# Three step streams instead of two woven loops in a convolution-attention, mixing and expert kernel

## What was changed

The step strings are replaced by one string ORDER for the whole run, with letters for three streams: f (`full`), m (`mix`) and r (`route`, new, split off `mix`). A class Plan counts from it, at build time, every semaphore value and PSUM slot; mix and route share two slots. The loops are gone: all batches are unrolled. The last step pair of `mix(b)` (the projections U6 and U7, and the last norm) now stands in the next turn, followed there by the next batch's s1, k0 and k1 before the first step of its convolution, and routing of batch b stands among that turn's steps. Batches 0 to 2 are routed in one piece of eight tiles, batch 3 in two of four, after all its mixing steps. The image load of a batch no longer stands behind the stores of the batch before it. Normalized rows lie in the tail of Vw instead of the query buffer, and ScalarE writes all eight of them (before, VectorE wrote four). The scales of the scores are folded into weights, so the row maximum is negated in one instruction, and the group norm has small buffers of its own.

```diff
-WEAVE = "mfmfmfmfmffmmfmfmmfmmfmfmfmmmfmfmmfmmfmfmmfmmfmfmfffmmffmfffmfmffmm"
+ROUTES = [1, 1, 1, 2]
+FIRST = "mfmfmfmmffmfmfmfmmmmffmffmfmfmfmmmmmmfmfmfmmfmffmfmffmmfmfmfffmff"
+TURN = "mmmffmrfrrmfmmffmffmmmmfmfmfmmfmfmfmmmmmmfmfmfmffmfmfmfmffmfmfffmffmfm"
+LAST_TURN = "mrmrmmrmmmmmmmmmmmmmmmmmmmmmmmmmmmmmmmmmmrrrrrr"
+ORDER = "f" * (5 + 3 * NT + 2) + FIRST + TURN + TURN + LAST_TURN
...
-        xr = shared2[:, 0:NT * C].rearrange("p (t c) -> p t c", t=NT)
+        xr = Vw[:, NB - NT:NB, :]
...
+            def load_channels(b):
+                sp.wait_ge(full_done, PLAN.done("f", b - 1, f"T{NT - 1}"))
+                sp.dma_start(xin[:, :, :], x_v[:, b, :, :]).then_inc(x_loaded, 16)
...
             def keep(b):
...
-                sp.dma_start(xs_v[:, at, :, :].rearrange("p o t c -> p (o t) c"), xr).then_inc(rows_stored, 16)
-                sp.wait_ge(rows_stored, b * 32 + 32)
-                sp.sem_inc(rows_kept, 1)
...
+                sp.wait_ge(xr_ready, (b + 1) * NT)
+                sp.dma_start(o_v[:, b, :, :], tb[:, :, 0:C]).then_inc(rows_stored, 16)
+                sp.dma_start(xs_v[:, b, :, :], xr).then_inc(rows_stored, 16)
+
+            load_channels(1)
+            load_tokens(1)
+            for b in range(1, B - 1):
+                load_channels(b + 1)
+                keep(b - 1)
+                load_tokens(b + 1)
+            keep(B - 2)
...
+            def route(b):
+
+                n = NT // ROUTES[b]
+                for j in range(ROUTES[b]):
+                    yield
+                    for s, e, count in PLAN.freed("r", b, f"rk{j}"):
+                        pe.wait_ge(drained_of[s, e], count)
+                    ps = slot("r", b, f"rk{j}")
+                    pe.wait_ge(sel_ready, b + (j + 1))
+                    sel = ohs[:, n * j:n * (j + 1), :].rearrange("p t e -> p (t e)")
+                    pe.matmul(ps[:, 0:n * E], tri[:, :], sel, start=True, stop=True)
+                    pe.matmul(ps[:, 512:512 + n * E], ones[:, :], sel, start=True, stop=True).then_inc(route_done, 1)
+                    yield
+                    yield
...
-                act.wait_ge(rows_kept, b + 1)
...
-                    link(dve.tensor_reduce(smx[:, i:i + 1], ps[:, :], AX.X, ALU.max))
-                    dve.tensor_scalar(sms[:, i:i + 1], smx[:, i:i + 1], -SC0, None, ALU.mult).then_inc(smax_ready, 1)
+                    dve.tensor_reduce(sms[:, i:i + 1], ps[:, :], AX.X, ALU.max, negate=True).then_inc(smax_ready, 1)
...
+                    if b > 0 and j == 2:
+                        dve.wait_ge(rows_stored, b * 32)
...
+                for j in range(ROUTES[b]):
+                    choose(j)
+                    yield
+                    weigh(j)
+                    yield
+                    enter(j)
+                    if j == ROUTES[b] - 1:
+                        link(dve.tensor_copy(taken[:, :], base[:, NT, :]))
+                    yield
...
-            with dve.Fori(0, B - 1) as b:
-                weave(full(b + 1), mix(b))
-            alone(mix(B - 1))
+            for _ in steps:
+                pass
```

More of the change, by code:

```diff
@@ L58, with full_steps @@
 FIELDS = 4 + PARTS
-def full_jobs():
-    jobs = [("gm", "D"), ("gv", "D"), ("g0", "AD"), ("g1", "AD"), ("v0", "AD"), ("v1", "AD"), ("S0", "A"), ("S1", "A")]
+def full_steps(b):
+    steps = [["gm"], ["gv"], ["g0", "g1"], ["v0", "v1"], ["S0", "S1"]]
     for i in range(NT):
[L65 to L77, removed]
+        steps += [[f"T{i}"], [f"S{i + 2}"] if i + 2 < NT else [], [f"O{i}"]]
+    return steps + [["X0"], ["X1"]]
@@ L85, in mix_jobs @@
-    jobs += [("a2t0", "A"), ("gl0", "D"), ("lt1", "D"), ("a2t1", "A"), ("gl1", "D")]
-    return jobs + [(f"U{t}", "D") for t in range(NT)] + [("rk0", "D"), ("rk1", "D")]
-SLOTS = 2
[L92 to L115, removed]
@@ L118 @@
-FULL, MIX = Jobs(full_jobs()), Jobs(mix_jobs())
-FULL_STEPS, MIX_STEPS, TAIL = 5 + 3 * NT + 2, 5 + NB + NB // 2 + 7, 7
-WEAVE = "mfmfmfmfmffmmfmfmmfmmfmfmfmmmfmfmmfmmfmfmmfmmfmfmfffmmffmfffmfmffmm"
[L122 to L133, removed]
+            steps.append([f"LP{i // 2}"])
@@ new lines, in mix_steps, with route_steps @@
+    steps += [["a2t0", "gl0"], ["lt1", "a2t1", "gl1"]]
+    return steps + [[f"U{t}", f"U{t + 1}"] for t in range(0, NT, 2)] + [[]]
+def route_steps(b):
+    return [step for j in range(ROUTES[b]) for step in ([], [f"rk{j}"], [])]
+ROUTES = [1, 1, 1, 2]
+STREAMS = {"f": full_steps, "m": mix_steps, "r": route_steps}
+DRAINED_BY = {"g": "AD", "v": "AD", "S": "A", "T": "AD", "O": "D", "gm": "D", "gv": "D", "X0": "A", "X1": "D",
+              "s": "A", "k": "A", "q": "A", "w": "D", "t": "AD", "ax": "D", "L": "D", "sm": "D", "kv": "D", "qk": "D", "vm": "D",
+              "gg": "D", "a": "D", "lt": "D", "LT": "A", "LP": "AD", "a2t": "A", "gl": "D", "U": "D", "rk": "D"}
@@ new lines, with drainers, __init__, done @@
+TAIL = 7
+FIRST = "mfmfmfmmffmfmfmfmmmmffmffmfmfmfmmmmmmfmfmfmmfmffmfmffmmfmfmfffmff"
+TURN = "mmmffmrfrrmfmmffmffmmmmfmfmfmmfmfmfmmmmmmfmfmfmffmfmfmfmffmfmfffmffmfm"
+LAST_TURN = "mrmrmmrmmmmmmmmmmmmmmmmmmmmmmmmmmmmmmmmmmrrrrrr"
+ORDER = "f" * (5 + 3 * NT + 2) + FIRST + TURN + TURN + LAST_TURN
+def drainers(name):
+    for n in (3, 2, 1):
+        if name[:n] in DRAINED_BY:
+            return DRAINED_BY[name[:n]]
+class Plan:
+    def __init__(self, order):
+        coming = {s: [(b, step) for b in range(B) for step in steps(b)] for s, steps in STREAMS.items()}
+        self.at, self.drain, self.slots, self.before = {}, {}, {}, {}
+        placed = {"f": [], "m": []}
+        seen = {s: 0 for s in STREAMS}
+        count = {(s, e): 0 for s in STREAMS for e in "AD"}
+        for s in order:
+            b, step = coming[s].pop(0)
+            group = placed["f" if s == "f" else "m"]
+            for name in step:
+                seen[s] += 1
+                self.at[s, b, name] = seen[s]
+                for e in drainers(name):
+                    count[s, e] += 1
+                    self.drain[s, b, e, name] = count[s, e]
+                self.slots[s, b, name] = len(group) % SLOTS + (0 if s == "f" else SLOTS)
+                self.before[s, b, name] = group[-SLOTS] if len(group) >= SLOTS else None
+                group.append((s, b, name))
+        assert not any(coming.values()), {s: len(left) for s, left in coming.items()}
+    def done(self, s, b, name):
+        return self.at[s, b, name]
+    def drained(self, s, b, e, name):
+        return self.drain[s, b, e, name]
+    def freed(self, s, b, name):
+        if self.before[s, b, name] is None:
+            return []
+        t, c, other = self.before[s, b, name]
+        return [(t, e, self.drain[t, c, e, other]) for e in drainers(other)]
@@ L136, in constants, with woven, batches, upto @@
+SLOTS = 2
+LAST = 13
+PLAN = Plan(ORDER)
+def woven(**streams):
+    def batches(stage):
+        for b in range(B):
+            yield from stage(b)
+    left = {s: batches(stage) for s, stage in streams.items()}
+    for s in ORDER:
+        next(left[s])
+        yield s
+def upto(steps, n):
+    for _ in range(n):
+        next(steps)
 def constants():
@@ L239, in build @@
                  for s in ("full", "mix", "last")}
+        norms["gn"] = tuple(sb(f"{n}_gn", [P] + more, stack=s1) for n, more in
+                            (("st", [2 * CC, 6]), ("mv", [CC, 2]), ("vr", [CC]), ("nt", [CC]), ("rs", [CC]), ("nm", [CC])))
         gme = sb("gme", [P, 2, CC], stack=s1)
@@ L415, in head_block, with slot @@
             return v[:, :, :, h // 2, h % 2, :]
[L417 to L423, removed]
+        def slot(s, b, name):
+            return psums[PLAN.slots[s, b, name]]
         def chunks(name):
@@ L542, in norm @@
                     pool.tensor_tensor(Ls[:, k], Ls[:, k], lrc[:, k].unsqueeze(2).to_broadcast([P, PAIRS, KB]), ALU.mult).then_inc(lp_ready, 1)
-                for _ in range(4):
+                for _ in range(3):
                     yield
+                pool.wait_ge(xn_act, b * XN_ACT + XN_ACT)
+                pool.wait_ge(xn_dve, b * (NT - XN_ACT) + (NT - XN_ACT))
+                if b > 0:
+                    pool.wait_ge(rows_stored, b * 32)
+                pool.tensor_tensor(tb[:, :, 0:C], xb[:, :, :], outb[:, :].unsqueeze(1).to_broadcast([P, NT, C]), ALU.add).then_inc(tb_biased, 1)
+                yield
                 for i in range(4):
@@ L558, in mix @@
                         yield
-                for _ in range(TAIL - 1):
+                for _ in range(TAIL):
                     yield
[L562 to L571, removed]
+            def route(b):
[3 more added lines that the diff above has]
+                    yield
+                    pool.wait_ge(entries_ready, b + (j + 1))
+                    pool.sem_inc(held, 1)
+                    for t in range(n * j, n * (j + 1)):
+                        for s in range(TOPK):
+                            pool.indirect_dma_start(out=lists, out_offset=bass.IndirectOffsetOnAxis(ap=posi[:, t, s:s + 1], axis=0),
```

(175 more changed lines are left out.)

190 lines of the change are left out of this document (75 added, 115 removed).

## What the kernel has to compute

```python
# L0: group norm, full attention over 1024 tokens, residual
h = group_norm(x); q, k, v = hf @ wq.T + bq, hf @ wk.T + bk, hf @ wv.T + bv
o = softmax(q @ k.T * 256 ** -0.5) @ v @ wo.T + bo
x = x + o
# L1 on layer-normed tokens: banded local attention (|i - j| <= 16, 8 heads of 32) and
# attention through 16 global tokens; each layer-normed, joined, projected; residual
t = t + lin(concat[ln(local), ln(glob)], out_w)
# L1 ffn on layer-normed tokens: top 2 of 8 experts by gate logits, softmax weights
h = silu(x @ W[e]) * (x @ V[e]);  y = y + gw[..., e] * (h @ W2[e])
t = t + y
```

## Baseline

| | |
|---|---|
| time, median of 3 runs | 1680.77 us (1676.01 to 1680.82) |
| profiled execution: its own time, its span | 1678.18 us, 1676.4 us |
| PE busy | 1425.9 us (85%) |
| DVE busy | 835.4 us (50%) |
| POOL busy | 583.1 us (35%) |
| ACT busy | 438.5 us (26%) |
| mean granted TensorE clock | 0.923 |
| chain that ended last | PE 64%, DVE 13%, issue 6%, DMA 6%, POOL 3%, ACT 2% |

### Profiler output for the unedited kernel

One profiled execution on the slowest core, in us unless ns is written; L12 is line 12 of the kernel. 1 busy time (PEld: TensorE's weight loads), 2 busy tenths in 40 slices (PEclk: granted clock), 3 DMA queues, 4 the chain that ended last, 5 costly groups with the idle time before them and its releaser, 6 DMA issues.

```text
span 1676.4 us, 29744 instructions
## 1 busy us (share of the span) xinstructions
PE 1425.9 (85%) x8556; PEld 1206.8 (72%) x8557; DVE 835.4 (50%) x2342; ACT 438.5 (26%) x774; POOL 583.1 (35%) x397
## 2 busy tenths in 40 slices
PE   5979898579998398996785179999989999999997
PEld 5766788437887177883674168888877888888886
DVE  4544567835677446776378523333333333333333
ACT  1313243122332123331141022222222222222221
POOL 1002131141310412303246365225777775552211
PEclk9979899879899798998897589999999999999999
DMA  6000000040000300002200424111333324121111
GB/s 183 1 26 26 1 2 1 1 102 1 1 1 1 87 16 1 1 1 50 77 1 1 97 62 108 30 26 28 101 94 101 100 33 110 23 32 28 29 17 17
DMA packets 63020, 67.69 MB, mean 40 GB/s; under 512 B 20928, under 2 KB 55232, under 8 KB 62880
## 3 DMA queue, kind: packets, MB, share of 16 engines
q1 hardware_dynamic: 36992, 47.50, 9.7%
q0 software_dynamic: 15680, 18.69, 6.9%
q10 hardware_dynamic: 10224, 0.08, 0.3%
HBM read 48.22 MB, written 18.30 MB: 40 GB/s over the span
## 4 chain that ended last, share of the span: by engine, by line
PE 64%; DVE 13%; issue 6%; DMA 6%; POOL 3%; ACT 2%; POOLq 1%; DVEq 0%; SPq 0%; ACTq 0%
PE ps L657 38%; PE ps L911 3%; PE ps L1063 3%; DMA normed_rows<-shared 3%; PE ps L765 2%; PE ps L774 2%; POOL WS L585 2%; PE ps L729 2%; PE ps L733 1%; PE ps L730 1%; PE ps L815 1%; PE ps L718 1%; DVE shared L1494 1%; PE ps L803 1%; PE ps L1040 1%
## 5 line engine op out<-in xcount | busy, mean ns | idle before, releaser
L657 PE MATMUL ps<-WS,XTh 128*128 x1136 | 390.4, 404 | 9.5 <-POOL WS L589 8.3
L1872 DVE TENSOR_TENSOR HB<-SA,ps 128x512 f32<-128x512 f32 x142 | 97.7, 688 | 397.8 <-ACT SA L1271 397.8
L657 PEld LDWEIGHTS ps<-WS,XTh 128*128 128x128 f32 x1136 | 215.9, 190 | 56.2 <-issue 10.7
L657 PE MATMUL ps<-WS,HTh 128*128 x1136 | 238.2, 294 | 0.3 <-issue 0.3
L657 PE MATMUL ps<-WS,XTl 128*128 x568 | 226.0, 398 | 0.0
L1271 ACT ACTIVATE SA<-ps 128x512 f32<-128x512 f32 x142 | 84.9, 598 | 433.1 <-PE ps L657 433.1
L621 POOL DMA_INDIRECT out_tokens<-YB,YI x71 | 113.3, 1595 | 208.5 <-DVE YB L1882 150.0
L657 PEld LDWEIGHTS ps<-WS,HTh 128*128 128x128 f32 x1136 | 185.3, 190 | 0.5 <-issue 0.5
L537 POOL TENSOR_TENSOR shared<-shared,lmx 128x384 f32<-128x384 f32 x64 | 52.9, 826 | 315.8 <-DVE lmx L1498 315.1
L657 PE MATMUL ps<-WS,HTl 128*128 x568 | 160.2, 282 | 0.0
L567 POOL DMA_INDIRECT expert_lists<-ent,posi x64 | 62.4, 975 | 215.5 <-DVEq L1699 197.5
(11 more groups left out here) (305 smaller groups left out, 2663.0 us busy)
## 6 DMA issues: line engine op xcount, KB each, us to landing
raw<-in_W SPq DMA_DIRECT2D x16, 1024.0 KB, 8.9
raw<-in_V SPq DMA_DIRECT2D x8, 1024.0 KB, 8.5
xin<-in_x SPq DMA_DIRECT2D x4, 1024.0 KB, 5.7
xb<-in_xtok SPq DMA_DIRECT2D x4, 1024.0 KB, 5.6
out_tokens<-tb SPq DMA_DIRECT2D x4, 1024.0 KB, 8.1
normed_rows<-shared SPq DMA_DIRECT2D x4, 1024.0 KB, 13.5
EN<-expert_lists ACTq DMA_DIRECT2D x71, 1.0 KB, 1.7
XB<-normed_rows,EN POOLq DMA_INDIRECT x71, 2.8
```

What stands on the lines that cost most here:

```text
L657: mm = pe.matmul(to, left[l], right[r], start=(k == 0 and n == 0), stop=(k == last and n == 2))
L1872: dve.tensor_tensor(HB[:, h, :], SA[:, h, :], psums[h][:, 512:1024], ALU.mult).then_inc(hb_done, 1)
```

## On the chip

The kernel now needs 6.5% less time.

The changed kernel took 1570.18 us (median of 4 runs, 1568.71 to 1571.18) against 1680.8 us of the kernel before: a ratio of 0.9347 (95% interval 0.9327 to 0.9367), about 110 us faster. The profiled execution has a span of 1567.3 us, 109.1 us less than before, and the mean granted clock rose from 0.923 to 0.952.

A forecast was written before the change was run, and what follows sets the result against it. TensorE sets the pace but is held up at three seams between batches. Gains of 21 + 21 + 14 us at the seams less 2 us in the tail make 54 us: 1627 us, between 1602 and 1656.

The forecast's parts named there:

- The way and the mechanism: First two seams: store, image load and routing hold TensorE; waits for masks, statistics and loop return, 25.9 us each, could go.
- The give-back at the seams: First two seams: group-norm chain starts behind the last combines and attention maximum, estimated 5 us given back per seam.
- The 3 us for routing that competes for VectorE: First two seams: moved routing work now competes for VectorE, about 3 us given back per seam.
- The clock: First two seams: a higher TensorE clock should return about 3 us at each.
- The work outside the seams: Stretches between the seams: no term in the forecast's sum, which covers only three seams and the last batch's tail.
- The third seam and the tail: Third seam, 20 us not busy, gives 14 us; last batch's routing, begun after all combines, costs 2 us.
- The loss from routing after all combines: Last batch: routing stays and now begins after all combines, 2 us added.
- The way in which it could have ended slower: Rank matmul holds TensorE 11 us per seam, blocking convolution; tail grows 10 us; 1690 us; chance of slower 0.04.

## Looking back

### Why the forecast of a faster kernel was right and its size half of what was measured

**Main cause.** The kernel got about 110 us faster (ratio 0.9347) above all because TensorE hardly waits any more at the two seams between convolutions: it is idle for 5.6 and 5.8 us there instead of 26.1 and 26.8 us, and the seams went from 60.3 and 60.4 us to 26.2 and 28.0 us. Before, the seam was one line of work: last combine, routing on VectorE, rows, store, image load, statistics. In the changed kernel the image is there before the seam begins, and routing stands among the steps of the next convolution. With the image load put back behind the finished stores the changed kernel lost 19 thousandths of the old time (31 us), with routing put back at the seam 13 (22 us), with both 26 (44 us), two fifths of the gain of 65. The early load alone, in the kernel before, gave 18 us. A second cause is the order of steps: the new order alone gave the kernel before 23 us, nearly all of it outside the seams. With less idle time the granted clock rose as well (0.923 to 0.952), and TensorE was busy for 1392.9 us instead of 1425.9 us.

**The way and the mechanism: right.** The forecast named store, load and routing as what holds TensorE at the seam, and TensorE's waits for masks (10.9 us), statistics (10.5 us) and the loop's return (4.5 us) as what could go, 25.9 us a seam. All three are gone there, and the idle time of the two seams fell by 20.4 and 21.1 us.

**The give-back at the seams: the size near, the reason not.** The forecast took 5 us a seam off again because the group-norm chain of the next image would start later. What TensorE still stands idle in the first seam is 5.6 us, but by luck: 0.9 us of it waits for the group norm and 1.1 us for the last combines, while 3.5 us wait until ScalarE drains the next mixing's first scores. That drain stands behind the eight normalized rows that ScalarE now writes (start us, us):

```profile
308.46 4.04 ACT L1259 ACTIVATE Vw<-tb,nm_last,rs_last 128x256 f32<-128x256 f32 x8 [9.40 <-DVEq L1667]
312.40 1.09 ACT L1204 ACTIVATE shared<-ps,sms 128x1024 f32<-128x1024 f32 x1
```

The 3 us for routing that competes for VectorE do not show: behind the seams TensorE's idle time fell too, by 6.2 and 8.6 us. The group-norm chain did not start later. From the last combine to the statistics of the next image it took 36.9 us before (320.2 to 357.1) and 10.6 us after (303.9 to 314.5), with the attention maximum and the row norm in that line. The chain from the statistics to the first copy of the normalized image grew shorter too, from 17.1 to 9.8 us, since the two group-norm matmuls no longer have 9.4 us of query projections between them. TensorE in the kernel before, first seam:

```profile
360.10 0.59 PE L673 MATMUL ps<-mv_full,gavg 128*128 128x2 f32 x2 [10.49 <-DVE mv_full L1369]
360.55 9.67 PE L765 MATMUL ps<-xnT,lqT 128*128 128x512 f32 x16
370.06 0.28 PE L677 MATMUL ps<-gvv,gavg 128*128 128x2 f32 x2
```

and in the changed kernel, where the line before them is a key projection and the projections of the queries follow:

```profile
318.87 0.28 PE L700 MATMUL ps<-mv_gn,gavg 128*128 128x2 f32 x2
320.08 0.35 PE L704 MATMUL ps<-gvv,gavg 128*128 128x2 f32 x2 [0.93 <-DVE gvv L1399]
320.30 6.25 PE L792 MATMUL ps<-xnT,lqT 128*128 128x512 f32 x14
```

TensorE took them in the order of its program, so the 9.67 us stood in front of a matmul of 0.28 us for which VectorE sat idle for 8.90 us; in the changed kernel VectorE waits 0.54 us for it.

**The clock: the failed term of the sum, 6 us forecast, some 30 us measured.** The forecast counted 3 us a seam for a higher clock. TensorE's busy time fell by 33.0 us over the whole execution, with 12 small rank matmuls less of 8556 (in the second turn four less are 1.1 us); the rest is the clock, which falls to 1.2 of its 2.4 GHz after TensorE has stood idle: the first seam's granted clock rose from 0.72 to 0.93, and with the load or routing put back it was 0.78 and 0.79. By the clock records of the two traces TensorE was busy at the lower level for 145.7 us before and 85.0 us after; as a matmul of 512 columns takes 0.59 us at the upper level and up to 1.20 us at the lower, half of the difference, 30 us, came back (an estimate). The second turn alone has 15.4 us less busy time, of which some 4 us are 16 matmuls that stand in a later window or are gone, and the third 10.1 us. The lower level also reaches behind the seam: in the stretch behind the first one the granted clock was 0.93 before and 0.97 after. The Trainium skill says in "TensorE: Matmul & The Clock Gate", section "What's actually happening", that the default state is throttled and that activity releases the throttle; the traces agree, with 0.72 in the seam that was 43% idle and 0.93 in the one that was 21% idle.

**The work outside the seams: put at nothing, 21 us measured.** The forecast's sum has terms for the seams and the last batch's tail only; the stretches between stand in it at nothing, with no reason given. TensorE's idle time in them fell by 6.4, 6.2 and 8.6 us in the three turns. The new order of steps alone, in the kernel before, took 4.7 us of idle time out of the first turn's stretch (18.9 to 14.2) and gave 23 us in all. The first turn, which has no seam of this kind ahead of it, gave 11.2 us in the changed kernel and nothing in the forecast.

So the forecast has 48 us of idle time and 6 us of clock, 54 us in all; measured are 76.1 us of idle time (41.5 in the two seams, 21 in the stretches outside them, 13.5 from the last convolution to the expert stage) and 33.0 us of busy time.

**The third seam and the tail: right in sum, by luck.** Forecast were 14 us gained and 2 us lost, 12 in all; measured are 13.0 us. Up to the last combine the stretch is 10.5 us shorter. The loss from routing after all combines is there, and larger: from the last combine to the last scatter it takes 33.6 us now (817.1 to 850.7) and took 28.2 us before (925.2 to 953.4). What stands behind the scatter is 7.9 us shorter, which the forecast did not have. The chain of waits at the end of this stretch, before and after (start us, us, what):

```profile
953.36 4.69 DMA expert_lists<-ent,posi
959.38 9.13 DMA EN<-expert_lists
969.50 2.81 DMA XB<-normed_rows,EN
```

```profile
850.66 4.68 DMA expert_lists<-ent,posi
856.29 1.75 DMA EN<-expert_lists
858.99 2.79 DMA XB<-normed_rows,EN
```

The load of the first tile's list entries (EN) took 9.13 us beside three weight loads of 1 MB each. SyncE issued these at 954.5 us, behind the last rows' store for which it had waited; they landed between 962.7 and 968.3 us. In the changed kernel nothing waits for that store there: they were issued at 827.6 us and had landed by 852.2 us, ahead of the list load. Of the eight kernels profiled, the four whose SyncE waits for that store had a list load of 4.1 to 9.1 us with these weights under way, the four whose SyncE does not one of 1.7 to 1.8 us with the weights landed; the weights' place alone was not tried.

**The way in which it could have ended slower did not come.** A rank matmul that holds TensorE in the middle of a convolution was forecast as the danger; in the three turns of the changed kernel no wait of TensorE for the masks stands in the trace. With routing put back at the seam it was there again, at 9.8 us. In the last mixing, with no convolution to fill it, TensorE still waited 20.7 us for masks, in three waits. Unrolling, the most visible part of the change, was worth 4 us by itself (ratio 0.9978).

**What stays open.** The load and routing put back together (44 us), the order (23 us) and unrolling (4 us) come to 71 of the 110 us if they add, which was not tried. About 3 us of the first turn outside the seam are explained by neither the order nor the loop. And with the load and routing both put back the seams took 39.3 and 48.3 us, not 60: how much the rows' earlier place (ahead of routing instead of behind it), the new order at the seam and the loop's return give there was not separated. The store left 9 us after the last combine in that kernel and 17 us after it before.

### What to carry to other kernels

At a seam between two iterations, follow the one line from the last result of the old to the first input of the new, and ask of each link whether it must stand there; here the image load stood behind a store it had nothing to do with, because one queue's program issued and awaited both. TensorE's waits sized the idle time of the seam well (25.9 us less 5, measured 20.4 and 21.1). Add to them what they do not show: the clock over the whole period between two equal events, as less idle time also makes the same matmuls shorter, and a new order of steps as a change of its own.

### What the runs showed of the hardware

A wait in SyncE's program holds every transfer issued behind it, whatever it loads: the image load was issued at 350.50 us, right behind the store's landing, though its buffer was free before the seam: in the kernel before with the load put ahead of the stores it was issued at 300.84 us, 13.6 us before the seam began. The Trainium skill says in "DMA: Bandwidth & Descriptors", section "Anatomy of one DMA — SWDGE (gpsimd) path", that DMA engines do not wait on semaphores and that a wait happens on the issuing sequencer; what is seen here on SyncE's queue agrees.

The same 1 MB transfers took longer beside the scatter of 8-byte entries. The store of the normalized rows landed after 12.0 to 13.1 us in the first seam of the four kernels in which the scatter ran beside it (10.2 to 16.2 us over all their batches), and after 7.0 to 7.5 us in the four in which it did not, or began in the store's last 2 us. The image load took 4.8 us without and 8.2 us with the scatter in three otherwise like kernels. That the scatter is the reason was not tried alone, and the four slower stores also read another buffer.

With a loop counter in a register VectorE ran 329 register instructions in the second turn, 0.04 us each by the records, and none of them with the loop unrolled. In the first seam the twelve small dependent VectorE instructions behind the second group-norm matmul took 2.33 us either way, and unrolling gave 4 us in three turns.
